# Attention and feed-forward on eight cores: the sums over the values in array tiles of 64x32 and two PSUM banks

## What was changed

The sums over the values are computed in tiles of 64x32: keys 0-63 of a key tile are summed in bank 6, keys 64-127 in bank 7. Bank 7 is taken from the first scores, which keep three banks. ScalarE copies both banks out, GpSimd adds the two halves, and the transposes wait for that sum.

```diff
-S1_BANKS, S2_BANKS, ACC, DENSE = (0, 1, 2, 7), (3, 4, 5), 6, 7
+S1_BANKS, S2_BANKS, ACC, DENSE = (0, 1, 2), (3, 4, 5), 6, 7
+SUMS = (ACC, DENSE)
...
-                chains.append([end, [(("osum", m), "ACT", 0.4), (("oturn", m), "PE", 0.11 * (STAGES[m][1] - STAGES[m][0])),
+                chains.append([end, [(("osum", m), "ACT", 0.9), (("oadd", m), "POOL", 0.25 * (STAGES[m][1] - STAGES[m][0]) + 0.1), (("oturn", m), "PE", 0.11 * (STAGES[m][1] - STAGES[m][0])),
...
-        osum = sb("osum", [P, 2, CH])
+        osum = sb("osum", [P, 2, 2, CH])
...
+                    elif kind == "oadd":
+                        n = step[1]
+                        w = (STAGES[n][1] - STAGES[n][0]) * P
+                        pool.wait_ge(s_osum, n + 1)
+                        pool.tensor_tensor(osum[:, n % 2, 0, 0:w], osum[:, n % 2, 0, 0:w], osum[:, n % 2, 1, 0:w],
+                                           ALU.add).then_inc(s_oadd, 1)
...
-                        act.activation(osum[:, n % 2, 0:w], banks[ACC][:, 0:w], ACT.Identity).then_inc(s_osum, 1)
+                        for half, bank in enumerate(SUMS):
+                            ins = act.activation(osum[:, n % 2, half, 0:w], banks[bank][:, 0:w], ACT.Identity)
+                        ins.then_inc(s_osum, 1)
...
                         for h in range(HG):
-                            ins = pe.matmul(banks[ACC][VW * h:VW * (h + 1), o + part * w:o + (part + 1) * w],
-                                            v_pad[:, j, g * HG + h, :], probs[:, U % RING, h, part * w:(part + 1) * w],
-                                            start=first, stop=U == LAST_UNIT[n], skip_group_check=True)
+                            for half, bank in enumerate(SUMS):
+                                keys = slice(half * HALF, (half + 1) * HALF)
+                                ins = pe.matmul(banks[bank][VW * h:VW * (h + 1), o + part * w:o + (part + 1) * w],
+                                                v_pad[keys, j, g * HG + h, :], probs[keys, U % RING, h, part * w:(part + 1) * w],
+                                                start=first, stop=U == LAST_UNIT[n], skip_group_check=True)
                         ins.then_inc(s_pv, 1)
                     elif kind == "oturn":
                         n = step[1]
-                        pe.wait_ge(s_osum, n + 1)
+                        pe.wait_ge(s_oadd, n + 1)
```

More of the change, by code:

```diff
@@ L497, in program @@
         s_osum, s_orec, s_onorm = sem("sums_out"), sem("sums_reciprocal"), sem("attention_normalised")
+        s_oadd = sem("sums_of_halves_added")
         s_xk, s_xr, s_ka = sem("xk"), sem("xr"), sem("ka")
@@ L1381, in _ @@
                         n = step[1]
-                        pe.wait_ge(s_osum, n + 1)
+                        pe.wait_ge(s_oadd, n + 1)
                         bank = opened(step)
                         for t in range(STAGES[n][1] - STAGES[n][0]):
-                            ins = pe.transpose(bank[:, t * P:(t + 1) * P], osum[:, n % 2, t * P:(t + 1) * P], ident[:, :])
+                            ins = pe.transpose(bank[:, t * P:(t + 1) * P], osum[:, n % 2, 0, t * P:(t + 1) * P], ident[:, :])
                         ins.then_inc(fill_done(step), 1)
```

## The program it belongs to

```python
q = apply_rope(heads(xn @ Wq + bq)); k = apply_rope(heads(xn @ Wk + bk)); v = heads(xn @ Wv + bv)
scores = einsum('bhid,bhjd->bhij', q, k) / sqrt(16)          # 16 heads of 16
scores = scores * tril + (1.0 - tril) * -1e9
out = einsum('bhij,bhjd->bhid', softmax(scores), v)          # the sums over the values
x = _layernorm(x + (x + out @ Wo + bo))
x = _layernorm(x + (x + ffn(x)))   # ffn: sigmoid(xr @ Wr.T) * (square(relu(xk @ Wk.T)) @ Wv.T)
```

## Baseline

| | before |
|---|---|
| median of 3 runs | 194.12 us (193.83 to 194.99) |
| profiled execution, slowest core | span 192.7 us (cores 190.7 to 192.7) |
| PE busy | 175.5 us (91%), 1744 matmuls |
| DVE busy | 145.0 us (75%) |
| ACT busy | 119.9 us (62%) |
| POOL busy | 76.6 us (40%) |

### Profiler output for the unedited kernel

The page is one execution under the profiler, slowest core; times in us unless marked ns, Lnnn a source line. Parts: engine busy times, 40 slices in busy tenths (PEclk is TensorE's granted clock), DMA queues, the critical chain, the costliest instruction groups (busy, mean ns, idle before and its releaser), DMA issues.

```text
span 192.7 us, 4878 instructions; the slowest of 8 cores (190.7 to 192.7 us)
## 1 busy us (share of the span) xinstructions
PE 175.5 (91%) x1744; PEld 103.0 (53%) x1744; DVE 145.0 (75%) x315; ACT 119.9 (62%) x256; POOL 76.6 (40%) x157
## 2 busy tenths in 40 slices
PE   6879999899899999999999998999999979878960
PEld 6854756755455544444454464455576534356950
DVE  0458999699999999999989988999950150338563
ACT  3244630601379888789699857999865576943412
POOL 3375840226143856773431314335130274223053
PEclk9999999999999999999999999999999996999997
DMA  5983736796331600000000000000000001100003
GB/s 130 240 266 92 222 115 133 165 248 171 97 90 51 153 8 3 1 4 3 4 1 3 4 0 0 4 0 6 5 0 1 3 2 54 54 3 0 2 0 109
DMA packets 12030, 11.79 MB, mean 61 GB/s; under 512 B 1285, under 2 KB 11494, under 8 KB 12006
## 3 DMA queue, kind: packets, MB, share of 16 engines
q1 hardware_dynamic: 12006, 11.48, 22.6%
HBM read 7.09 MB, written 4.19 MB: 59 GB/s over the span
## 4 chain that ended last, share of the span: by engine, by line
PE 61%; DVE 22%; POOL 5%; issue 4%; ACT 2%; DMA 2%; POOLq 0%; SPq 0%; DVEq 0%; ACTq 0%
DVE mx L909 17%; PE bank L1376 15%; PE bank L1159 12%; PE bank L1286 8%; PE bank L1151 7%; PE bank L1309 6%; PE bank L1419 3%; DMA x_sb<-in_x 2%; PE bank L1385 2%; POOL rdev L654 2%; DVE stats L799 2%; POOL z L771 2%; PE bank L1294 2%; PE bank L1397 1%; PE bank L1410 1%
## 5 line engine op out<-in xcount | busy, mean ns | idle before, releaser
L1072 ACT ACTIVATE probs<-bank 128x512 f32<-128x512 f32 (+2 forms) x160 | 79.5, 555 | 26.1 <-PE bank L1309 25.1
L909 DVE TENSOR_REDUCE mx<-bank 128x1 f32<-128x512 f32 (+3 forms) x160 | 89.6, 626 | 4.0 <-PE bank L1294 2.2
L1286 PE MATMUL bank<-k_stack,q_stack 48*128 48x512 f16 (+3 forms) x192 | 48.6, 328 | 2.5 <-DVE mx L909 0.8
L1376 PE MATMUL bank<-probs,v_padded 128*32 128x256 f32 (+2 forms) x640 | 46.5, 372 | 2.0 <-POOL probs L733 0.8
L1309 PE MATMUL bank<-q_stack,k_stack 50*128 50x256 f16 (+3 forms) x288 | 46.7, 276 | 0.2 <-issue 0.2
L1286 PEld LDWEIGHTS bank<-k_stack,q_stack 48*128 48x128 f16 x192 | 15.7, 93 | 31.4 <-issue 15.7
L733 POOL TENSOR_SCALAR_AFFINE_SELECT probs<-probs 128x512 f32<-128x512 f32 x32 | 20.6, 644 | 28.4 <-ACT probs L1072 28.4
L1294 PE MATMUL bank<-mask 64*128 64x128 f16 (+1 forms) x192 | 22.8, 216 | 0.0
L1376 PEld LDWEIGHTS bank<-probs,v_padded 128*32 128x32 f32 x640 | 14.1, 108 | 14.3 <-issue 11.4
L1309 PEld LDWEIGHTS bank<-q_stack,k_stack 50*128 50x128 f16 x288 | 16.0, 94 | 6.2 <-issue 5.9
L1294 PEld LDWEIGHTS bank<-mask 64*128 64x128 f16 x192 | 15.1, 95 | 2.6
(11 more groups left out here) (123 smaller groups left out, 247.7 us busy)
## 6 DMA issues: line engine op xcount, KB each, us to landing
k_stack<-k_parts SPq DMA_DIRECT2D x16, 96.0 KB, 3.3
q_stack<-q_parts SPq DMA_DIRECT2D x16, 96.0 KB, 3.7
k_parts<-parts_k SPq DMA_DIRECT2D x4, 256.0 KB, 4.3
q_parts<-parts_q SPq DMA_DIRECT2D x4, 256.0 KB, 4.1
out<-zo SPq DMA_DIRECT2D x3, 256.0 KB, 2.2
x_sb<-in_x SPq DMA_DIRECT2D x2, 256.0 KB, 3.7
x_sb<-in_x SPq DMA_DIRECT2D x1, 512.0 KB, 7.8
cos_sb<-in_cos SPq DMA_DIRECT2D x2, 256.0 KB, 6.6
```

Of the source, the lines that this page charges most:

```text
L909: dve.tensor_reduce(mx[:, n % 2, half, at:at + tiles * (number - 1) + 1:tiles], bank[:, 0:number * w].rearrange("p (h w) -> p h w", h=numb ...
L1072: act.activation(probs[:, U % RING, heads[0]:heads[-1] + 1:2, 0:w], banks[S2_BANKS[slot]][:, 0:w * len(heads)] .rearrange("p (h t) -> p h ...
L1286: ins = pe.matmul(banks[S1_BANKS[slot]][:, k * w:(k + 1) * w], q_st[base:base + STACK, pair, t * P:(t + 1) * P], k_st[base:base + STACK, p ...
L1376: ins = pe.matmul(banks[ACC][VW * h:VW * (h + 1), o + part * w:o + (part + 1) * w], v_pad[:, j, g * HG + h, :], probs[:, U % RING, h, part ...
```

## Measured

New time over old: 1.166, so slower.

The changed kernel takes 227.59 us, the median of four runs (225.71 the lowest), against 194.18 us: a ratio of 1.166, 95% interval 1.158 to 1.175.

The account below looks back on a forecast made before the run. VectorE (maxima of first scores) and PE were taken as full together, PE alone bounding from 135 us. 194.1 - 3 (draining) + 4 (lost bank) + 1.1 (copy and add at the end) = 196 us, range 190 to 203.

Parts of the forecast that it names:

- Three banks leave VectorE one bank ahead: one more microsecond of idling per 20 us, 4 us in all.: In the VectorE-bound stretch, a dense result or piece of sums in between leaves VectorE one bank ahead: 4 us lost.
- Draining is spared where sums and scores are both in tiles of 64 rows: 3 us.: On PE, switches between scores and sums drain 0.12 and 0.14 us; at most 8 us after 135 us, 3 us taken.
- If the eight tiles did not run side by side, each piece of sums would cost up to 0.43 us more, which reaches past the range.: Risk in PE's sums: without the eight tiles side by side, up to 0.43 us more per piece, past the range.
- The second copy and the add lie on the end path once; the eleven others run on engines with room.: In the last stage, second copy (0.45 us) and add (half of 1.27 us) cost about 1.1 us; others have room.

## Looking back

### Why the prediction failed

The main cause of the loss is the bank taken from the first scores, the ones whose maxima VectorE takes. With that alone (three banks, one line changed, sums in tiles of 128x32) the kernel took 229.1 us against 195.2, a ratio of 1.176 (1.168 to 1.184); the whole change measured 1.166 (1.158 to 1.175). The prediction gave 196 us with 190 to 203 as the range.

- *Three banks leave VectorE one bank ahead: one more microsecond of idling per 20 us, 4 us in all.* This is the step that failed. The direction was right, the size was off by 30 us, and the price was looked for in the wrong place. The bank was taken for a buffer, whose loss is paid at run time. That price exists: with the old order of the steps kept and one bank taken away the kernel took 206.4 us, 12 us more, three times the 4. But the bank number also goes into the model that lays out the order of the steps. With the changed kernel's order and all four banks in place, so that no bank was short, it still took 218.9 us, a ratio of 1.126, and TensorE's loads for first scores waited only 2.9 us for VectorE. With that order and three banks it was 224.7 us; the two prices overlap. In the changed kernel TensorE does parts of the feed-forward where it did first scores before: up to the last stage's maxima these and the output projection took 20.4 us of TensorE in place of 5.2 (20.7 with that order on four banks, 4.7 with the old order on three). The maxima wait 26.4 us for scores in place of 1.9, and the last are merged at 182.8 us of the span in place of 139.7 (at 175.7 and 151.6 in those two runs).
- *Draining is spared where sums and scores are both in tiles of 64 rows: 3 us.* Nothing was spared. From scores of 512 columns to sums was 0.32 us (0.33 before), from sums to scores 0.59 us (0.57 before). With tiles of 64x32 on the upper rows alone, four banks and the old order, cores 0 to 3 had spans of 193.8 to 195.5 us, against 190.7 to 192.1 before. With the old order and three banks, tiles of 64x32 without the second copy and the add took 208.0 us, tiles of 128x32 206.4 us.
- *If the eight tiles did not run side by side, each piece of sums would cost up to 0.43 us more, which reaches past the range.* The time came out where 80 such pieces would have put it (34 us), but they do run side by side: 16 records take 0.59 us. The sum would have fitted a cause that is not there; only the spacing in the timeline rules it out.
- *The second copy and the add lie on the end path once; the eleven others run on engines with room.* For the durations this held: in the last stage the copy of 256 columns (0.38 us) and the add (0.72 us) stand once at the end, and in the changed order tiles, copy and add together made some 3 us (227.6 against 224.7, with intervals that overlap). The reason given is wrong, though: room on an engine does not help what stands behind a waiting add in its queue. With the old order and the add put right behind the copy the kernel took 226.0 us, without second copy and add 208.0 us. In the slower of the two, the cuts of the diagonal tile stood behind the add in GpSimd's queue, TensorE stood 6.0 us for cuts (0.8 us in the other), and its mean granted clock was 0.60 from 75 to 95 us (1.00 in the other). How the 18 us divide between the waits and the clock is not shown.
- *The clock* was not in the prediction. On the changed kernel's cores a granted clock of 0.964 goes with 221.3 us and 0.920 with 226.6 us. Carried on to the 0.991 of before, that is about 218 us: by this estimate, which takes all of the difference between the cores for clock, some 7 of the 33 us go with it. No run holds the clock and changes the rest, so it stays an estimate.

Of the loss of 33 us the changed order on four banks shows 24, taking away the fourth bank from it 6 more, and tiles, copy and add 3. Within the order, the bank number is the larger part: laying the order out for four banks, but with the longer copy and the add in the model's chains, gave 202.2 us (1.038). What rule of the model puts the feed-forward ahead of the first scores when it counts three banks was not tried, nor whether a better order for three banks exists; 206.4 us with the old one shows that 229.1 us is not what three banks must cost.

### What to carry to other kernels

Before a constant is changed, look for everything that reads it: here a bank number also fed a planner, and the new order of the steps cost more than the missing buffer. Where an engine has almost no idle time (VectorE was busy for 19.7 of 20 us), price the loss of one of its buffers by taking the buffer away alone, a one-line run (229.1 against 195.2 us here), before building the rest. An operation put into an engine's queue costs what waits behind it, not only its own duration: adds of 0.7 to 1.3 us and second copies of 0.4 to 0.6 us made 18 us with the old order of the steps.

### What the runs showed of the hardware

Tiles of 64x32 in one bank per row half cost hardly more than tiles of 128x32 for the same sums: 16 matmul records and as many loads in 0.59 us, against 8 in 0.57 us. But they lost an adjacency that the wide tiles had. The transposes of the maxima use 128 rows and 8 columns; next to them sums of 128x32 stood closer, as PE's timeline of the kernel before shows:

```profile
96.21 0.42 PE L1376 MATMUL bank<-probs,v_padded 128*32 128x128 f32 x8
96.47 0.27 PE L1356 MATMUL bank<-ident,mparts 128*8 128x128 f16 x2
96.59 0.64 PE L1376 MATMUL bank<-probs,v_padded 128*32 128x256 f32 x8
```

With sums in tiles of 64x32 on the upper rows alone (the other half of the keys left out), all else as before:

```profile
95.35 0.42 PE L1376 MATMUL bank<-probs,v_padded 64*32 64x128 f32 x8
95.70 0.28 PE L1356 MATMUL bank<-ident,mparts 128*8 128x128 f16 x2
95.91 0.64 PE L1376 MATMUL bank<-probs,v_padded 64*32 64x256 f32 x8
```

Sums to transposes went from 0.26 to 0.35 us and back from 0.12 to 0.21 us, 0.09 us for each switch of shape here.

TensorE's granted clock fell where it had only short waits. In the run of the whole change with the old order of the steps, these stretches show it (columns: us, busy PE, PEld, DVE, ACT, POOL (x instructions), clock, DMA, GB/s):

```profile
76.00:77.00 1.00, 0.62 (x18) 0.13 (x8) 0.96 (x4) 0.79 (x2) 0.00 (x0) 1.00 0.01 4
77.00:78.00 1.00, 0.67 (x10) 0.50 (x11) 0.95 (x3) 1.00 (x3) 0.00 (x0) 1.00 0.00 0
78.00:79.00 1.00, 0.74 (x8) 0.24 (x6) 1.00 (x2) 1.00 (x4) 0.76 (x1) 1.00 0.00 0
79.00:80.00 1.00, 0.06 (x2) 0.00 (x0) 1.00 (x3) 0.91 (x2) 1.00 (x2) 0.57 0.00 0
80.00:81.00 1.00, 0.76 (x16) 0.26 (x16) 0.41 (x1) 0.00 (x0) 1.00 (x3) 0.50 0.00 0
...
88.00:91.00 3.00, 3.00 (x46) 1.32 (x32) 1.21 (x3) 1.42 (x5) 2.83 (x3) 0.50 0.00 0
```

TensorE was busy for 0.62, 0.67 and 0.74 us of three microseconds at the full clock, with no wait longer than 0.71 us, and then stood for 1.17 us, in which the clock fell. It was still at 0.50 from 88 to 91 us, where TensorE was busy all the time; over 75 to 95 us the mean was 0.60, with TensorE busy for 17.74 of 20 us.
